# The recurrence layer's joins and gates moved from VectorE to GpSimd, in an eight-core network kernel

**Profiler page.** How to read it: one execution, slowest core, us unless ns; L and a number is a source line. 1 busy time by engine, 2 the same in 40 slices (tenths; PEclk the granted TensorE clock), 3 DMA queues, 4 the chain that set the end, 5 groups by cost and what they waited for, 6 DMA issues and landing times. The chain is left out here.

```text
span 2758.0 us, 62269 instructions; the slowest of 8 cores (2739.5 to 2758.0 us)
## 1 busy us (share of the span) xinstructions
PE 2143.0 (78%) x25996; PEld 1548.9 (56%) x25996; DVE 2097.5 (76%) x4388; ACT 1627.4 (59%) x2493; POOL 399.2 (14%) x915
## 2 busy tenths in 40 slices
PE   3899999999999997769886553627676637777988
PEld 3799999999999653667664211212211212366766
DVE  5899989999888356544744999998999997554553
ACT  4999999999999121253222656655666664343431
POOL 2444444444443000000000000000000000000000
PEclk9999999999999998889997877868887878898999
DMA  8777777777775432500624000030212126530234
GB/s 276 233 241 237 237 233 241 237 237 238 231 237 174 145 141 83 175 1 12 232 92 148 0 31 34 27 111 16 80 54 76 57 102 201 189 105 1 81 103 160
DMA packets 117160, 379.80 MB, mean 138 GB/s; under 512 B 10256, under 2 KB 23184, under 8 KB 114064
## 3 DMA queue, kind: packets, MB, share of 16 engines
q1 hardware_dynamic: 109968, 363.24, 39.8%
q10 hardware_dynamic: 6912, 12.59, 1.2%
HBM read 312.44 MB, written 63.36 MB: 136 GB/s over the span
## 5 line engine op out<-in xcount | busy, mean ns | idle before, releaser
L273 ACT ACTIVATE stat_patches<-stat_patches,stat_shift,stat_rstd 128x384 f32<-128x384 f32 x1024 | 635.2, 692 | 85.0 <-POOL stat_shift L259 84.6
L412 DVE BATCH_NORM_STATS2 stat_raw<-stat_patches 64x6 f32<-64x384 f32 x1024 | 489.7, 536 | 24.1 <-DMA stat_patches<-patches 24.0
L302 PE MATMUL stat_conv_ps<-stat_patches,held 128*64 128x64 f32 x12288 | 416.0, 225 | 10.4 <-issue 5.6
L302 PEld LDWEIGHTS stat_conv_ps<-stat_patches,held 128*64 128x64 f32 x12288 | 386.2, 139 | 16.0 <-issue 6.7
L319 PE MATMUL stat_gram_ps<-stat_y 128*128 128x129 f32 x2048 | 296.7, 287 | 0.0
L319 PEld LDWEIGHTS stat_gram_ps<-stat_y 128*128 128x128 f32 x2048 | 247.8, 191 | 17.4
L1437 ACT ACTIVATE wkv_own<-wkv_gap,wkv_col 128x512 f32<-128x512 f32 x96 | 69.2, 721 | 264.7 <-DVE wkv_gap L1680 259.3
L279 ACT ACTIVATE stat_y<-stat_conv_ps 128x384 f32<-128x384 f32 x256 | 217.5, 850 | 7.2 <-PE stat_conv_ps L302 6.9
L446 DVE COPY stat_y<-stat_conv_ps 128x384 f32<-128x384 f32 x256 | 210.8, 824 | 7.3 <-PE stat_conv_ps L302 7.3
L1702 DVE TENSOR_TENSOR_SCAN wkv_past<-wkv_own,wkv_past,wkv_gap 128x512 f32<-128x512 f32 x168 | 214.7, 1278 | 0.0
L257 POOL TENSOR_TENSOR stat_rstd<-stat_var,stat_half 128x8 f32<-128x8 f32 x128 | 212.9, 1663 | 10.7
(11 more groups left out here) (271 smaller groups left out, 4340.7 us busy)
## 6 DMA issues: line engine op xcount, KB each, us to landing
stat_patches<-patches SPq DMA_DIRECT2D x256, 768.0 KB, 4.7
f_again<-after SPq DMA_DIRECT2D x24, 768.0 KB, 5.5
held<-after SPq DMA_DIRECT2D x20, 768.0 KB, 8.9
after<-wkv_h ACTq DMA_DIRECT2D x48, 256.0 KB, 2.0
wkv_h_again<-after SPq DMA_DIRECT2D x16, 768.0 KB, 6.1
after<-f_again SPq DMA_DIRECT2D x12, 768.0 KB, 5.7
out<-f_again SPq DMA_DIRECT2D x12, 768.0 KB, 5.2
held<-L_toeplitz SPq DMA_DIRECT2D x1, 6144.0 KB, 24.4
```

Source lines behind the costliest of these rows:

```text
L273: ins = act.activation(at, at, ACT.Relu, bias=shift[:, n // 2 % 2, k:k + 1], scale=rstd[:, n // 2 % 2, k:k + 1])
L302: ins = pe.matmul(conv_ps[64 * image:64 * image + 64, b % BANKS, PATCHES * c:PATCHES * (c + 1)], toeplitz[:, CHUNK * (s % CHUNKS) + GROUP ...
L412: ins = dve.bn_stats(raw[:, s % 2, image * JOBS + g, :], patches[0:64, s % BUFFERS, image, GROUP * g:GROUP * (g + 1), :].rearrange("p c n ...
```

**Timings so far.**

| what | value |
|---|---|
| median of 3 runs (lowest to highest) | 2764.45 us (2758.4 to 2816.14) |
| the profiled execution: its time, its span on the slowest core | 2759.8 us, 2758.0 us |
| busy over the span: PE, VectorE, ScalarE, GpSimd | 78%, 76%, 59%, 14% |
| 1600 to 1700 us of the span: VectorE, ScalarE, GpSimd busy | 99.28, 64.96, 0.00 us |
| 2000 to 2100 us of the span: VectorE, ScalarE, GpSimd busy | 98.84, 64.17, 0.00 us |
| store of one chunk of `h`, issue to landing (median of 48) | 2.0 us |

**Reference program.**

```python
def wkv_scan(w, u, k, v):
    def step(carry, kv_t):
        p, q, o = carry
        no = maximum(o, u + kt);  A = exp(o - no);  Bw = exp(u + kt - no)
        y = (A * p + Bw * vt) / (A * q + Bw)
        no2 = maximum(w + o, kt);  A2 = exp(w + o - no2);  B2 = exp(kt - no2)
        return ((A2 * p + B2 * vt, A2 * q + B2, no2), y)
    ...
k, v, r = xs @ Wk.T, xs @ Wv.T, xs @ Wr.T          # per token, 192 channels
x_fwd = wkv_scan(real_w, u, k, v)
x_bwd = flip(wkv_scan(real_w, u, flip(k, 1), flip(v, 1)), 1)
h = sigmoid(r) * 0.5 * (x_fwd + x_bwd)
h = layernorm(h) * ln_g + ln_b
out = h @ Wo.T
```

**Change tried.**

`join` and `gating` go to GpSimd, each with waits of its own: a join waits for its quotient and for `own_value` two units later (the instruction in front of `past_scan`), a gating for its join, its gate and the `divide` of the next unit. A new semaphore `joined` keeps VectorE's `fractions` from writing over a quotient that is not joined yet. In VectorE's order `divide(i, u - 2)` moves from between the two `past_scan` to ahead of the next unit's `top_scan`, and `top_gap` comes directly behind that scan. A chunk is stored by ScalarE's queue one unit later than before.

```diff
@@ -1241,9 +1241,6 @@
         t, r = divmod(u, 2 * STEPS)
         return t * STEPS + max(r - STEPS, 0)
 
-    def folds(u):
-        return u + seconds(u)
-
     def kv_job(t, b, which):
         return t * JOBS + ORDER.index(b) * 2 + which
 
@@ -1294,8 +1291,8 @@
         x_in_s = [sem(f"x_in{t}") for t in range(TILES)]
         normed_rest = sem("normed_rest")
         normed, job_made, job_read = sem("normed"), sem("job_made"), sem("job_read")
-        trend, weighted, sums, fraction, inverse, folded, gated = (
-            sem(n) for n in ("trend", "weighted", "sums", "fraction", "inverse", "folded", "gated"))
+        trend, weighted, sums, fraction, inverse, folded, joined, gated = (
+            sem(n) for n in ("trend", "weighted", "sums", "fraction", "inverse", "folded", "joined", "gated"))
         columns = sem("columns")
         h_stored = [sem(f"h_stored{n}") for n in range(SLOTS)]
         squared, stats_made, var_ready, rs_ready, out_made, scaled, out_ready = (
@@ -1396,8 +1393,35 @@
 
         @block.gpsimd
         def _(pool):
+            def join(i, u):
+                t, s, d, c = unit(u)
+                if second(u):
+                    chunk = h[:, slot_of(t, c)[0], :]
+                    pool.wait_ge(folded, i * UNITS + u + 1)
+                    if u + 2 < UNITS:
+
+                        pool.wait_ge(sums, i * 4 * UNITS + 4 * (u + 2) + 2)
+                    pool.tensor_tensor(chunk, chunk, ratio[:, u % 3, 1, :], ALU.add).then_inc(joined, 1)
+
+            def gating(i, u):
+                t, s, d, c = unit(u)
+                if second(u):
+                    chunk = h[:, slot_of(t, c)[0], :]
+                    pool.wait_ge(joined, i * BLOCKS + seconds(u + 1))
+                    pool.wait_ge(job_read, i * TILES * JOBS + gate_job(t, GATES.index(c)) + 1)
+
+                    pool.wait_ge(folded, i * UNITS + min(u + 2, UNITS))
+                    pool.tensor_tensor(chunk, chunk, gate[:, c * T:(c + 1) * T], ALU.mult).then_inc(gated, 1)
+
+            gn.power(pool, 0)
             for i in range(pairs):
-                gn.power(pool, i)
+                for u in range(UNITS + 1):
+                    if u:
+                        gating(i, u - 1)
+                    if u < UNITS:
+                        join(i, u)
+                    if u == AHEAD - 2 and i + 1 < pairs:
+                        gn.power(pool, i + 1)
 
         @block.scalar
         def _(act):
@@ -1523,8 +1547,9 @@
                         final(before, v)
                     if i == pairs - 1 and v >= EARLY:
                         final(i, v - EARLY)
-                    if v >= 3 and second(v - 3):
-                        store_h(i, v - 3)
+                    if v >= 4 and second(v - 4):
+                        store_h(i, v - 4)
+                store_h(i, UNITS - 2)
                 store_h(i, UNITS - 1)
 
             recurrence(0, None)
@@ -1705,6 +1730,7 @@
             def fractions(i, u):
                 t, s, d, c = unit(u)
                 dve.wait_ge(sums, i * 4 * UNITS + 4 * u + 4)
+                dve.wait_ge(joined, i * BLOCKS + seconds(max(u - 2, 0)))
                 dve.scalar_tensor_tensor(out=ratio[:, u % 3, :, :], in0=past[:, d, :, :], scalar=col[:, PAST, t:t + 1],
                                          in1=own[:, u % 3, :, BODY[d]], op0=ALU.mult, op1=ALU.add).then_inc(fraction, 1)
 
@@ -1716,21 +1742,6 @@
                 if not second(u):
                     dve.wait_ge(h_stored[slot], (i * uses + used) * 16)
                 dve.tensor_tensor(h[:, slot, :] if not second(u) else over, over, ratio[:, u % 3, 0, :], ALU.mult).then_inc(folded, 1)
-
-            def join(i, u):
-                t, s, d, c = unit(u)
-                if second(u):
-                    chunk = h[:, slot_of(t, c)[0], :]
-                    dve.wait_ge(folded, i * folds(UNITS) + folds(u) + 1)
-                    dve.tensor_tensor(chunk, chunk, ratio[:, u % 3, 1, :], ALU.add).then_inc(folded, 1)
-
-            def gating(i, u):
-                t, s, d, c = unit(u)
-                if second(u):
-                    chunk = h[:, slot_of(t, c)[0], :]
-                    dve.wait_ge(folded, i * folds(UNITS) + folds(u + 1))
-                    dve.wait_ge(job_read, i * TILES * JOBS + gate_job(t, GATES.index(c)) + 1)
-                    dve.tensor_tensor(chunk, chunk, gate[:, c * T:(c + 1) * T], ALU.mult).then_inc(gated, 1)
 
             def final_result(i, b, t):
                 m = b * TILES + t
@@ -1773,34 +1784,23 @@
                     divide(before, UNITS - 1)
                 top_carry(i, 0)
                 top_scan(i, 0)
-                if before is not None:
-                    join(before, UNITS - 2)
                 top_gap(i, 0)
-                if before is not None:
-                    join(before, UNITS - 1)
-                    gating(before, UNITS - 2)
-                    gating(before, UNITS - 1)
-                else:
+                if before is None:
                     dve.wait_ge(prepared, 5)
                 normalise(2, slice(0, TOKENS))
                 for u in range(UNITS):
                     if u + 1 < UNITS:
                         top_carry(i, u + 1)
                     own_carry(i, u)
+                    if u >= 2:
+                        divide(i, u - 2)
                     if u + 1 < UNITS:
                         top_scan(i, u + 1)
+                        top_gap(i, u + 1)
                     own_value(i, u)
-                    if u + 1 < UNITS:
-                        top_gap(i, u + 1)
                     past_scan(i, u, 0)
-                    if u >= 2:
-                        divide(i, u - 2)
                     past_scan(i, u, 1)
-                    if u >= 2:
-                        join(i, u - 2)
                     fractions(i, u)
-                    if u >= 2:
-                        gating(i, u - 2)
                     if u == AHEAD - 1 and i + 1 < pairs:
                         gn.statistics(dve, i + 1)
                     if u == AHEAD and i + 1 < pairs:
@@ -1816,8 +1816,6 @@
                     recurrence(i + 1, i)
             for u in (UNITS - 2, UNITS - 1):
                 divide(pairs - 1, u)
-                join(pairs - 1, u)
-                gating(pairs - 1, u)
             for step in range(UNITS - EARLY, FINAL_UNITS):
                 final(pairs - 1, step)
 
```

**After the run.** The edit cost 3.4% of the run time.

| kernel | median | ratio to before, 95% interval |
|---|---|---|
| before | 2764.01 us | |
| after | 2856.54 us | 1.0341 [1.0321, 1.0362] |

The account below looks back on a forecast made before the run. The prediction took VectorE to bound the recurrence: 55 us saved, against +48 and +12 us of reciprocal waits, +10 us lost overlap and +11 us for stores, gave +26 us, 2791 us, range 2740 to 2860.

Parts of the forecast that it names:

- 55 us saved on VectorE: In the recurrence, 48 joins and 48 gatings leave VectorE, about 1.15 us for each of 48 units: 55 us off the path.
- 70 us for the new order: In VectorE's loop, `divide` at a unit's head waits for reciprocals, +48 and +12 us; `top_gap` loses overlap, +10 us.
- 11 us for the later stores: A chunk's store leaves one unit later and lands 2.0 us after, too late for a slot wanted four times: +11 us.
- GpSimd's own work should hide: In the recurrence, GpSimd's 512-column products take 0.95 us each, hidden under a scan of 1.28 us, adding nothing.
- its rival: Scans and GpSimd products exclude each other; 96 products of 0.95 us join VectorE's path, 2882 us; chance 0.25.
- The twelve units in which ScalarE makes a batch of gates: There `divide` waits nearly the whole 4 us for the reciprocal, before 0.36 us: +48 us in twelve batches.
- Some 40 other units: In ordinary first-half units `divide` waits an estimated 0.3 us for the reciprocal, in some 40 units: +12 us.
- The lost overlap of `top_gap`: `top_gap` directly behind its scan loses 0.1 us of overlap in 96 units: +10 us.

**Why the prediction was wrong.**

The prediction was 2791 us (2740 to 2860), 26 us slower; measured were 2856.5 us, 92.5 us slower, 3.4%. It had four terms: 55 us saved on VectorE, 70 us for the new order, 11 us for the later stores, nothing for GpSimd. The time lies 3.5 us inside the upper end of the range, but by a cost that the sum had put at nothing; that is luck.

The main cause of the loss is the collision of GpSimd's products with VectorE. With the products cut to 8 of 512 columns and nothing else changed, the ratio to the kernel before fell from 1.0341 to 1.0046: 81 us, more than the work taken from VectorE had saved.

- **The step that failed: "GpSimd's own work should hide" under a scan of 1.28 us.** Hardly any of it hides. A product that needs 1.26 us alone was released 0.26 us into the scan, waited for the scan's end and ended 1.06 us behind it, and the next VectorE instruction waited for the product: the subtraction behind the scan (`top_gap`) went from a mean of 0.684 us to 1.068 us over 96 places, about 1.57 us where a product stood ahead of it. A join or a gating that cost VectorE 0.67 or 0.68 us as its own instruction costs it 0.84 us on average as GpSimd's (81 us for 96). The prediction held this as its rival, with a chance of 0.25 and 91 us. The mechanism was the rival's; that its price came near the 81 us is in part luck, as it took 0.95 us for a product, half of one of 1024 columns.
- **What could have been read before.** The trace of the kernel before has the collision in a Fourier layer, on both sides. The prediction took 1.89 us as the product's true length and left the 3.81 us row as a possibility; GpSimd's timeline there and VectorE's beside it, before the change:

```profile
1147.04 1.89 POOL L723 TENSOR_TENSOR f_saved<-f_first,f_zero 128x1024 f32<-128x1024 f32 x1 [8.37 <-ACT f_first L741]
...
1196.50 3.81 POOL L723 TENSOR_TENSOR f_saved<-f_first,f_zero 128x1024 f32<-128x1024 f32 x1 [45.53 <-ACT f_first L741]
```

```profile
1196.27 2.29 DVE L1096 SCALAR_TENSOR_TENSOR f_planes<-f_half_way,f_planes 128x2048 f32<-128x2048 f32 x1
1198.59 3.87 DVE L1099 SCALAR_TENSOR_TENSOR f_planes<-f_planes,f_half_way 128x2048 f32<-128x2048 f32 x1
```

  The slow product began 0.23 us into a VectorE instruction with two inputs, and ended at 1200.31, 1.75 us behind its end; the next VectorE instruction, also with two inputs, took 3.87 us where the shortest of its four takes 2.27. That is the pattern of the recurrence after the change. Whether a scan would behave like these was open; the chip says that it does.
- **The saving, 55 us, was about right.** With VectorE's new order alone, and joins and gatings still its own, the kernel took 2807.12 us (ratio 1.0170); with both on GpSimd, on 8 columns, 2773.12 us (1.0046). The ratio falls by 1.24%, 34 us. In the second kernel VectorE waits 7.4 us for the stores of slots of `h` and 7 us more for reciprocals (52.4 against 45.6 us), so an estimate of the saving is 48 us.
- **The new order was told rightly in its mechanism and sized too high: 70 us forecast, 47 us measured** with the order changed alone. `divide`, moved to the head of a unit, meets a reciprocal that ScalarE has not finished. The twelve units in which ScalarE makes a batch of gates were priced at 4 us each, 48 us; they waited between 0.8 and 4.0 us, 35 us together. Some 40 other units were priced at 0.3 us, 12 us; 18 waited, mostly for 0.15 us, 3 us together. The lost overlap of `top_gap` came to about the 10 us forecast. `divide` stood 3.8 us into a unit before (1656.94 to 1660.70), and not the five that the prediction says; its sum does not use them.
- **The later stores cost 7.4 us in four waits**, where 11 us were forecast for four: a finished chunk leaves one unit later, and VectorE waits until its slot is free.

The measured parts by their ratios: order +47, work taken away net of its later waits -34, collision +81, together the 94 us of the ratio 1.0341. They add up because each is the step from one kernel to the next; the rows of the traces bear out two of them by themselves, with 37 us of added waits and some 10 us of lost overlap for the order and 81 us of longer VectorE instructions for the collision. With GpSimd's work kept, VectorE's old order put back and the gating released at the start of a scan again, the kernel took 2797.58 us (1.0118 [1.0097, 1.0138]): the collision alone turns the saving into a loss, and the order comes on top. Had the products been hidden and the order been the whole loss, that kernel would have come to about 2710 us.

The Trainium skill, page "SBUF — State Buffer", section "Who interferes with whom", says that a VectorE instruction with two SBUF inputs contends with a GpSimd instruction that reads SBUF, and not with one that only writes. The runs agree, for scans also: a product released into a scan took 2.1 us, and with both products replaced by memsets of the same columns, released at the same places, all 96 took 0.52 us.

**What to carry to other kernels.**

Before work goes from VectorE to GpSimd, price it as if each instruction that reads SBUF stopped VectorE, when VectorE's neighbours have two SBUF inputs: here that made 0.67 us of work cost 0.84 us. Releasing it at the start of a long instruction did not overlap the two here, it only chose which instruction paid. And look for the collision in the trace that you have, by the spread of one instruction's durations (1.89 to 3.81 us here) and by what the other engine ran at those moments.

**What the hardware showed that was not expected.**

A wait for the other engine is inside the duration of an instruction, so VectorE's busy time rose from 2097.5 to 2133.5 us although 65 us of work had left it. Its idle time shows the waits of the new order, and nothing of the collision.

At the end of the recurrence, where VectorE's instructions take one tensor from PSUM and one from SBUF, or, as `BATCH_NORM_STATS2` does, one from SBUF alone, the two engines do run side by side, each at its usual length (timeline after, VectorE and GpSimd):

```profile
2391.05 1.27 POOL L1414 TENSOR_TENSOR wkv_h<-wkv_h,wkv_kvg 128x512 f32<-128x512 f32 x1
2391.07 0.69 DVE L1759 BATCH_NORM_STATS2 wkv_raw_seen<-wkv_kvg 128x6 f32<-128x512 f32 x1
...
2391.68 0.68 DVE L1753 TENSOR_TENSOR wkv_out_ps<-wkv_out_ps,wkv_spread 128x512 f32<-128x512 f32 x1
2392.28 1.26 POOL L1404 TENSOR_TENSOR wkv_h<-wkv_h,wkv_ratio 128x512 f32<-128x512 f32 x1
2392.39 0.75 DVE L1755 SCALAR_TENSOR_TENSOR wkv_kvg<-wkv_out_ps,wkv_col,wkv_kvg 128x512 f32<-128x512 f32 x1
```

A product of 512 columns takes 1.26 us there; the 0.95 us of the prediction, half of a product of 1024 columns, was too little.

One tensor from SBUF is not always free of the collision. In the kernel before, three of VectorE's `TENSOR_SCALAR` with one tensor from SBUF took 4.17 us beside GpSimd's products at 1147.04 and 1149.08, of 1.89 us each, where the three ahead of them took 1.46 us:

```profile
1145.64 1.46 DVE L1017 TENSOR_SCALAR held<-held,f_gn_rstd,f_gn_shift 128x512 f32<-128x512 f32 x3
1147.54 4.17 DVE L1017 TENSOR_SCALAR held<-held,f_gn_rstd,f_gn_shift 128x512 f32<-128x512 f32 x3 [0.44 <-DMA held<-after]
```

What tells it from `BATCH_NORM_STATS2` was not tried.
